# A transformer layer with routed experts: the guard's branch at the end, value products between the first sets, zeros multiplied during the first load

## The edit

Every engine now runs the attention pass without asking the flag, writes the output, and reads the flag at its program's end; only if the flag is 0 does it run the layer again over all keys (semaphore counts go on from the first pass, `since`). The value products move from the projections to between the first score sets, and into two other banks; half the squares and the bound move behind the projections. TensorE multiplies zeros while the first loads run. Loads are cut and ordered anew, and several inputs are laid out on the host so that a partition's row is contiguous. The written orders of all engines are rearranged.

```diff
+    WK_PARTS = ((0, 256), (256, 512), (512, 1024))
+    IDLE_MATMULS = 7
...
+        VALUE_DVE = (1, 2, 4)
-        TURN_DVE = (2, 10, 14)
+        TURN_DVE = (0, 1, 2, 3, 6, 12, 15)
-        SQ0 = 3
+        SQUARES_AFTER = {6: (0, 1), 9: (2, 3, 4), 12: (5, 6, 7)}
+        value_ps = (misc_ps, head_ps, misc_ps, head_ps, misc_ps, head_ps, misc_ps, misc_ps)
...
 # sync: the loads
-            for n in range(2):
-                sp.dma_start(wk_sb[:, n * 512:(n + 1) * 512], w_k[:, n * 512:(n + 1) * 512]).then_inc(ld_wk[n], 16)
-            sp.dma_start(x_sb[:], x.rearrange("b t d -> t b d")).then_inc(ld_x, 16)
-            sp.dma_start(wv_sb[:], w_v).then_inc(ld_wv, 16)
+            load_wk(0)
+            load_wk(1)
+            sp.dma_start(x_sb[:], x).then_inc(ld_x, 16)
+            load_wk(2)
+            sp.dma_start(wq_sb[:], w_q).then_inc(ld_wq, 16)
             load_ctx(0)
             load_ctx(1)
-            sp.dma_start(wq_sb[:], w_q).then_inc(ld_wq, 16)
+            sp.dma_start(wv_sb[:], w_v).then_inc(ld_wv, 16)
...
 # scalar
-            act.dma_start(ctxk_sb[:], ctx_t[:, :, 0:T].rearrange("b d k -> d b k")).then_inc(ld_ctxk, 16)
+            for n in range(2):
+                act.dma_start(ctxk_sb[:, 2 * n:2 * n + 2, :], ctx_k[:, 2 * n:2 * n + 2, :]).then_inc(ld_ctxk[n], 16)
...
+            def values_out(u):
+                b, hf = u // 2, u % 2
+                act.wait_ge(proj, N_PROJ + u + 1)
+                nc.scalar.activation(v_sb[:, b, 8 * hf:8 * hf + 8, :], value_ps[u][:].rearrange("p (h d) -> p h d", h=8),
+                                     ACT.Copy).then_inc(proj_act, 1)
...
             def common(attention):
                 if attention:
+                    square(8)
+                    square(9)
+                    values_out(0)
+                    square(10)
                     exps(0)
+                    square(11)
                     exps(1)
+                    square(12)
+                    values_out(3)
                     exps(2)
...
+            common(attention=True)
             masked_keys_vanish = read_flag(act)
-            with act.If(masked_keys_vanish == 1):
-                common(attention=True)
-            with act.Else():
+            with act.If(masked_keys_vanish == 0):
+                lap[0] = 1
+                act.wait_ge(ld_x, 32)
                 general()
                 common(attention=False)
...
 # tensor
+            pe.wait_ge(zero_done, 1)
+            for n in range(IDLE_MATMULS):
+                nc.tensor.matmul(misc_ps[:], blank[:, 0:P], blank[:], start=True, stop=True)
...
-            pe.wait_ge(ld_wv, 16)
-            for b in range(B):
-                for hf in range(2):
-                    nc.tensor.matmul(proj_bank(PROJ_V + 2 * b + hf), ctxk_sb[:, b, :], wv_sb[:, hf * 512:(hf + 1) * 512],
-                                     start=True, stop=True).then_inc(proj, 1)
...
+            def values(u):
+                b, hf = u // 2, u % 2
+                if u == 0:
+                    pe.wait_ge(ld_wv, 16)
+                take(value_ps[u], *value_left(u))
+                nc.tensor.matmul(value_ps[u][:], ctxk_sb[:, b, :], wv_sb[:, hf * 512:(hf + 1) * 512],
+                                 start=True, stop=True).then_inc(proj, 1)
...
             def common(attention):
                 if attention:
                     score_set(0, 0)
+                    values(0)
                     score_set(0, 1)
+                    values(1)
                     score_set(1, 0)
+                    values(2)
                     score_set(1, 1)
+                    values(3)
                     score_set(2, 0)
+                    turn_probs(0)
                     score_set(2, 1)
-                    turn_probs(0)
+                    values(4)
+                    turn_probs(1)
+                    values(5)
...
```

More of the change, by code:

```diff
@@ L227, in perceiver_layer @@
-        ld_wk = [sem(f"ld_wk{i}") for i in range(2)]
+        names = """ld_x ld_wv ld_wq ld_wo ld_attn ld_ffn1 ld_ffn2 stored consts_ident consts_done zero_done ln1_stats ln1_mv
+            ln1_var ln1_rstd ln1_out ln1_T xnT_ready proj proj_act proj_dve scores maxes probs_done sums rsums
+            scaled probs_T pt_act pt_dve headsT_ps headsT_done attn_ps x1_done ln2_stats ln2_mv ln2_var
+            ln2_rstd ln2_shift x1b_done ln2_T kq_ps K_done tq_done tk_done Q_done Q2_done K2_done QK2_done
+            K2V_done hb_done KV_done Kc_done KVc_done Krec_done SQ_done SQK2_done Oar_done Oma0_done K2O_done
+            S2_done Oma_done proj_ps x2_done ln3_stats ln3_mv ln3_var ln3_rstd ln3_shift ln3_T logits_ps
+            lmax_done lexp_done lrec_done probE_ps top_step sel_done selT_ps route_step gates_done h1_ps
+            gelu_done h2_ps ctx_squared w_squared ksum_done wsum_done bound_ps bound_step flag_ready g_room
+            g_ctx g_staged g_qk_ps g_qk g_scores_ps g_masked g_max g_values g_exp g_turned g_turned_sb g_pv
+            g_rec g_head""".split()
@@ L228, in perceiver_layer @@
+        ld_wk = [sem(f"ld_wk{i}") for i in range(len(WK_PARTS))]
+        ld_ctxk = [sem(f"ld_ctxk{i}") for i in range(2)]
         ld_ctx = [sem(f"ld_ctx{i}") for i in range(GUARD_LOADS)]
@@ L244, in left, with since, value_left @@
+        lap = [0]
+        def since(done):
+            return PASS_ENDS[done.name] if lap[0] else 0
         def left(j):
             return (proj_act, j // 3 + 1) if j % 3 == 0 else (proj_dve, j - j // 3)
-        TURN_DVE = (2, 10, 14)
+        VALUE_DVE = (1, 2, 4)
+        def value_left(u):
+            on_dve = sum(1 for k in range(u + 1) if k in VALUE_DVE)
+            return (proj_dve, PROJ_DVE + on_dve) if u in VALUE_DVE else (proj_act, PROJ_ACT + u + 1 - on_dve)
+        TURN_DVE = (0, 1, 2, 3, 6, 12, 15)
@@ L250, in turner @@
+        TURN_ACT = (4, 5, 7, 8, 9, 10, 11, 13, 14)
         def turner(i):
-            on_dve = sum(1 for k in range(i + 1) if k in TURN_DVE)
-            return (pt_dve, on_dve) if i in TURN_DVE else (pt_act, i + 1 - on_dve)
+            if i in TURN_DVE:
+                return pt_dve, since(pt_dve) + TURN_DVE.index(i) + 1
+            return pt_act, since(pt_act) + TURN_ACT.index(i) + 1
         def unit(i):
             return i // 4, i // 2 % 2, i % 2
-        WSUM_J = (14, 17)
-        BOUND_Q = 6
@@ L270, in perceiver_layer @@
+        bound_ps_bank = misc_ps
+        rows_ps = (misc_ps, misc_ps, misc_ps, head_ps)
+        turn2_ps = (misc_ps, misc_ps, misc_ps, misc_ps)
+        gate_ps = (misc_ps, misc_ps, misc_ps, misc_ps)
+        mix_ps = (misc_ps, head_ps, head_ps, misc_ps)
+        turn3_ps = (head_ps, head_ps, misc_ps, head_ps)
+        logit_ps = (head_ps, head_ps, misc_ps, head_ps)
+        picked_ps = (misc_ps, misc_ps)
         pick_ps = misc_ps
@@ L312, in _, with write_out @@
             sp.dma_start(wg_sb[:], w_g).then_inc(ld_attn, 16)
-            sp.dma_start(w1_sb[:], w_1.rearrange("e d f -> d e f")).then_inc(ld_ffn1, 16)
-            sp.dma_start(w2_sb[:], w_2.rearrange("e (c p) d -> p e c d", p=P)).then_inc(ld_ffn2, 16)
+            sp.dma_start(w1_sb[:], w_1).then_inc(ld_ffn1, 16)
+            sp.dma_start(w2_sb[:], w_2).then_inc(ld_ffn2, 16)
+            def write_out():
+                for b in range(B):
+                    sp.wait_ge(y_step[b], since(y_step[b]) + NE - PE_EXPERTS[b] + (1 if PE_EXPERTS[b] else 0))
+                sp.dma_start(out.rearrange("b t d -> t b d"), y_sb[:]).then_inc(stored, 16)
+            write_out()
             masked_keys_vanish = read_flag(sp)
             with sp.If(masked_keys_vanish == 0):
+                lap[0] = 1
+                sp.wait_ge(stored, 16)
+                sp.dma_start(x_sb[:], x).then_inc(ld_x, 16)
                 with sp.Fori(0, B) as b:
@@ L350, in _ @@
             nc.gpsimd.memset(Oma_sb[:, :, 0:1], 0.0).then_inc(Oma0_done, 1)
-            pool.wait_ge(ld_wk[0], 16)
-            pool.wait_ge(ld_wk[1], 16)
+            for n in range(len(WK_PARTS)):
+                pool.wait_ge(ld_wk[n], 16)
             pool.wait_ge(ld_wq, 16)
@@ L667, in common @@
                 if attention:
+                    turned(10)
+                norm2(1)
+                if attention:
                     turned(11)
+                heads_out(5)
+                if attention:
+                    turned(13)
                 post_input(1)
-                if attention:
-                    turned(12)
-                    turned(13)
                 post_key_gate(1)
@@ L743, in proj_bank @@
                 return score_ps[j % 4][:]
[L745 removed]
+            pe.wait_ge(zero_done, 1)
+            for n in range(IDLE_MATMULS):
+                nc.tensor.matmul(misc_ps[:], blank[:, 0:P], blank[:], start=True, stop=True)
             for c in range(IC):
[L747 to L759 removed]
+                room = proj_bank(c)
+                for n, (a, z) in enumerate(WK_PARTS):
+                    if c * P == a:
+                        pe.wait_ge(ld_wk[n], 16)
```

(158 more changed lines are left out.)

572 lines of the change are left out of this document (277 added, 295 removed).

## The computation

```python
x = x + xattn(_layernorm(x), ctx, ctx, w_q, w_k, w_v, w_o)    # causal softmax(q k' / 8) v, then w_o
x = x + attn(_layernorm(x), Wq1, bq1, Wk1, bk1, Wk2, bk2, Wproj, bproj)
x = x + ffn(_layernorm(x), Wg, W1, W2)

# attn: K = exp(linear(x, Wk1)); S = cumsum(K * x) / cumsum(K); Q = sigmoid(linear(x, Wq1))
#       O_ar = S * Q; O_ma = cumsum(K2 * E) * Q2, shifted by a token; linear(O_ar + O_ma, Wproj)
# ffn:  probs = softmax(x @ Wg); each expert takes its 64 best tokens, other tokens their best expert;
#       out = sum over e of gate_e * (gelu(x @ W1[e]) @ W2[e])
# scores = scores + (1 - mask) * -10000: a masked key counts only if the scores are very large
```

## Where the time went without the edit

| | |
|---|---|
| time, median of 3 | 121.71 us |
| the profiled execution's own time; its span | 121.1 us; 119.3 us |
| TensorE busy (share of the span) | 105.0 us (88%) |
| VectorE, ScalarE, GpSimd busy | 83.8, 75.8, 55.3 us |
| granted clock of TensorE | 1.0 in every slice |
| ScalarE, one square of 128x512 (16 of them) | 619 ns, and 0.19 us to read the sum |
| ScalarE, one exponential of 128x128 (64 of them) | 393 ns |
| GpSimd, one scaling of 128x512 (16 of them) | 1049 ns |
| output, from issue to landing | 2.8 us |

### Profiler output for the unedited kernel

How to read it: one execution, slowest core, us unless ns; L and a number is a source line. 1 busy time by engine, 2 the same in 40 slices (tenths; PEclk the granted TensorE clock), 3 DMA queues, 4 the chain that set the end, 5 groups by cost and what they waited for, 6 DMA issues and landing times.

```text
span 119.3 us, 2427 instructions
## 1 busy us (share of the span) xinstructions
PE 105.0 (88%) x812; PEld 80.6 (68%) x812; DVE 83.8 (70%) x230; ACT 75.8 (64%) x189; POOL 55.3 (46%) x117
## 2 busy tenths in 40 slices
PE   0399999997959999999989977999989999989970
PEld 0143544432636666978978956998979999979870
DVE  0049566977499797987699893488965379897840
ACT  4025889950298878859976243799996986233900
POOL 4036092100036636595389898879853000001940
PEclk9999999999999999999999999999999999999999
DMA  2999999992000000000000000000000000000003
GB/s 69 342 419 423 429 405 301 329 306 79 8 0 0 3 0 5 0 3 0 0 5 0 0 5 0 0 0 0 0 8 3 0 0 5 0 0 0 5 5 96
DMA packets 6320, 9.71 MB, mean 81 GB/s; under 512 B 544, under 2 KB 4768, under 8 KB 5792
## 3 DMA queue, kind: packets, MB, share of 16 engines
q1 hardware_dynamic: 5776, 9.25, 22.5%
q10 hardware_dynamic: 528, 0.26, 0.8%
HBM read 9.25 MB, written 0.26 MB: 80 GB/s over the span
## 4 chain that ended last, share of the span: by engine, by line
PE 48%; POOL 18%; DVE 17%; issue 6%; DMA 4%; ACT 3%; SPq 1%; POOLq 0%; DVEq 0%; ACTq 0%
PE score_ps L834 6%; PE score_ps L770 6%; PE score_ps L758 6%; DMA x_sb<-in_x 4%; PE score_ps L930 4%; PE turn_ps L845 4%; PE head_ps L855 3%; PE misc_ps L876 3%; DVE won L1360 3%; DVE work L1363 3%; PE score_ps L826 3%; ACT probs L534 3%; POOL rstd L366 2%; PE score_ps L749 2%; PE turn_ps L948 2%
## 5 line engine op out<-in xcount | busy, mean ns | idle before, releaser
L427 POOL TENSOR_TENSOR probs<-probs,rinv 128x512 f32<-128x512 f32 x16 | 16.7, 1049 | 18.3 <-DVE rinv L1251 18.3
L534 ACT ACTIVATE probs<-score_ps,negmax 128x128 f32<-128x128 f32 x64 | 17.7, 393 | 7.0 <-DVE negmax L1238 6.9
L930 PE MATMUL score_ps<-xfT,w_sb 128*128 128x128 f32 x128 | 17.0, 277 | 0.0
L930 PEld LDWEIGHTS score_ps<-xfT,w_sb 128*128 128x128 f32 x128 | 15.5, 192 | 0.0
L604 ACT ACTIVATE probs<-score_ps 128x512 f32<-128x512 f32 x16 | 9.4, 598 | 8.3 <-PE score_ps L930 8.2
L433 POOL TENSOR_SCALAR ctx_sb<-ident,gate 128x128 f32<-128x128 f32 x8 | 4.7, 609 | 19.1 <-DVE gate L1440 19.1
L749 PE MATMUL score_ps<-ctxk_sb,wk_sb 128*128 128x512 f32 x16 | 8.8, 698 | 5.3 <-DMA ctxk_sb<-in_ctx_t 5.0
L1238 DVE TENSOR_REDUCE negmax<-score_ps 128x4 f32<-128x512 f32 x16 | 10.6, 677 | 2.6 <-PE score_ps L834 2.5
L1249 DVE TENSOR_REDUCE rsum<-probs 128x4 f32<-128x512 f32 x16 | 10.8, 673 | 0.8 <-ACT probs L534 0.8
L834 PEld LDWEIGHTS score_ps<-kT_sb,qT_sb 64*128 64x128 f32 x128 | 8.1, 187 | 4.2 <-issue 4.2
L834 PE MATMUL score_ps<-kT_sb,qT_sb 64*128 64x128 f32 x128 | 10.6, 293 | 0.0
(11 more groups left out here) (182 smaller groups left out, 218.7 us busy)
## 6 DMA issues: line engine op xcount, KB each, us to landing
ctx_sb<-in_ctx SPq DMA_DIRECT2D x4, 1024.0 KB, 11.6
w_sb<-in_w SPq DMA_DIRECT2D x1, 1024.0 KB, 7.7
wk_sb<-in_w_k SPq DMA_DIRECT2D x2, 256.0 KB, 3.9
wv_sb<-in_w_v SPq DMA_DIRECT2D x1, 512.0 KB, 6.3
wq_sb<-in_w_q SPq DMA_DIRECT2D x1, 512.0 KB, 11.0
wo_sb<-in_w_o SPq DMA_DIRECT2D x1, 512.0 KB, 16.5
ctxk_sb<-in_ctx_t ACTq DMA_DIRECT2D x1, 256.0 KB, 4.2
x_sb<-in_x SPq DMA_DIRECT2D x1, 256.0 KB, 4.8
```

The lines of the kernel that those rows point to most:

```text
L427: nc.gpsimd.tensor_tensor(probs[:, i % PB], probs[:, i % PB], rinv[:, i, :].unsqueeze(2).to_broadcast([P, 4, T]), ALU.mult).then_inc(scale ...
L534: a = nc.scalar.activation(probs[:, i % PB, j, :], score_ps[i % 4][:, j * T:(j + 1) * T], ACT.Exp, bias=negmax[:, i, j:j + 1])
L930: mm = nc.tensor.matmul(score_ps[k % 2][:, (2 * e2 + f) * T:(2 * e2 + f + 1) * T], w1_sb[:, 2 * ep + e2, f * P:(f + 1) * P], xfT[:, b, :], ...
```

## A guess before measuring

TensorE was taken to set the time, busy for 105.0 of the profiled 119.3 us. The terms summed as 121.7 - 0.5 - 1.7 - 2.2 - 1.4 = 115.9 us, range 112.6 to 119.0.

## Measured

Faster: a run takes 2.5% less time than it did.

The kernel after takes 118.2 us (median of four runs, 117.78 to 118.35), the kernel before 121.28 us (median of four); the ratio is 0.9751, with a 95% interval of 0.9712 to 0.9789, from which one execution of 267.09 us is left out. The time forecast was 115.9 us in a range of 112.6 to 119.0; of the 5.8 us forecast as gain, about 3.0 came. The profiled execution of after took 118.2 us, with a span of 116.4 us (before: 121.1 and 119.3).

The account below looks back on a forecast made before the run.

Parts of the forecast that it names:

- the start: Before TensorE's first product, at 5.03 us: smaller first loads and longer rows may bring it forward by 0.5 us.
- the slow phase: First products, about four steps at half rate: multiplied zeros put this into the wait for data, saving 1.7 us.
- the handover: Projections to attention: the eight value products fill TensorE's waits for the last query copy and the exponentials, 2.2 us back.
- the middle: Between 60 and 75 us, TensorE behind GpSimd: earlier softmax and a shorter GpSimd queue bring back 1.4 of 1.9 us.
- the end: The tail, routing and store: left as it is, with no gain or loss forecast.
- the strongest way to end slower: First score sets: ScalarE's squares and value copies make it fall behind, some 8 us of waits, 124 us; slower: chance 0.05.

## Looking back

### Why the prediction was right in its direction and too large

The forecast was 115.9 us, a gain of 5.8; 118.2 us were measured, a gain of 3.0 us (ratio 0.9751, interval 0.9712 to 0.9789). The direction and the range held. Of the four terms the start came in full, the slow phase to about two thirds, the handover to under half and the middle not at all; and a term for the end was missing.

The main cause of the measured gain is the front: TensorE reaches the first scores 3.8 us sooner than before, after taking out the 6.87 us of value products that moved behind that point (19.00 us against 29.64 - 6.87 = 22.77). On the chain of waits, where the products do not overlap, it is 3.60 us: 0.56 from the earlier start, 1.81 from the keys (8.99 us before, 7.18 now, the wait for a bank included), 0.85 from the wait for the last query copy, and 0.38 from the guard's two bound products, which only moved. The kernel before, with only the zeros and two key copies moved ahead of the norm, took 119.29 us instead of 121.35. That is 2.1 us, two thirds of the change's gain. The other edits, the loads and the moved branch among them, were not run one by one; what they bring is read from the trace.

- **The start, 0.5 us forecast.** The first real product starts at 4.27 us instead of 5.03, 0.76 us sooner (0.6 on the chain of waits). The new loads allow more: with the zeros left out it started at 3.65 us, so the zeros take back about 0.6 us. Which of the changed loads does it, the smaller size, the order or the contiguous rows, was not tried.
- **The slow phase, 1.7 us forecast.** The forecast let the zeros cover it. They cover most of it: the first two key products take 2.07 us instead of 3.19 (4.27 to 6.34 us, before 5.03 to 8.22), so about 1.1 us came. Behind the zeros the first half-size steps still run at half rate, 0.42 and 0.35 us apart, before they come 0.22 us apart; in three other traces that begin with the same zeros the eight steps took 2.4 to 2.9 us. The forecast also missed a condition. With the zeros alone in the kernel before, the time was 121.05 instead of 121.35 us, because the sixth product then waits 0.78 us for a bank that VectorE copies out behind the norm. It takes the copies ahead of the norm, which the change had and the forecast did not name, to keep the gain.
- **What the zeros also hold.** With them left out of the kernel after, three of four runs took 121.3 to 121.5 us, all of the gain; the fourth took 118.77. In the traced one, of 121.54 us, the norm on VectorE had slipped into GpSimd's two squares of the weights, and took 4.39 us instead of 1.51. The forecast priced the zeros by TensorE's steps only.
- **The handover, 2.2 us forecast.** The step that failed is that the value products "are only moved", at their old length. Both waits of TensorE went, 0.9 us for the last query copy, which counts in the front, and 1.4 us for the exponentials. But between the score sets a product takes 1.05 us on the chain, as one block 0.86. The first weight load of such a product takes 0.19 us and starts only at the end of the short score steps (20.17 us, the last of them ending at 20.24), so it seems to stand open there; the difference has that size. Seven of the eight products stand so, 1.3 us in all, and about 0.9 of the 2.2 us is left.
- **The middle, 1.4 us forecast.** It did not come. TensorE's idle time from the first scores to the last sum fell from 4.6 us (86.07 less 81.48 busy) to 3.1 (92.90 less 89.81), by 1.5 us, which the wait for the exponentials alone accounts for. Between 50 and 80 us it is idle for 1.8 us, as it was for 1.9 between 60 and 75. That GpSimd would be relieved was right: it held 20.1 us of the chain of waits there before, and none now. But the chain now runs over ScalarE for 9.8 us, 3.8 of them three loads of its function tables, and TensorE's longest waits there are for VectorE (0.5 and 0.4 us). What would loosen it was not tried. So from the first scores on, 86.07 + 6.87 = 92.94 us became 92.90: the longer products (1.3 us) and the bound products that moved in (0.4) used up what the wait for the exponentials had cost.
- **The end, left as it was in the forecast.** It grew from 3.59 to 4.50 us. VectorE now loads the flag behind its last sum (0.9 us) and then jumps over the second pass (branch at 112.8, arrival at 116.1 us, while the output's queue was through at 115.5). Before, it jumped as well but loaded nothing there, and arrived with the output, at 118.9 us. The output itself took 3.1 us to land instead of 2.8. With the load put ahead of its last two sums, it arrived 0.5 us before the output's queue, and the end took 3.9 us; the time, 117.84 us, does not differ from 118.2 beyond the noise.

That ScalarE would fall behind with its squares, the strongest way to end slower, did not happen with the products between the sets. With them as one block it did: TensorE stood still for 2.0 us, its granted clock fell to 0.5, and the time was 121.84 us; with the squares ahead of the exponentials, 120.38. So the order of value products and squares guards against 2.2 to 3.6 us that the change itself would have opened; against the kernel before it gains the 0.9 us named above.

### What to carry to other kernels

Products that fill a wait have to be priced at the length that they have there, beside their new neighbours, and not at the one that they had in a block. Whether multiplied zeros have covered a slow phase is read from the spacing of the first real steps behind them, in more than one execution; and zeros that outlast the wait for data hold the first product back. A faster engine gains only up to the next buffer that another engine has yet to empty, so the copies that free buffers come first. And at the end of a program every engine's own way out counts: what can be loaded ahead of a last branch is loaded there, and each engine's arrival is read beside that of the output.

### What the runs showed of the hardware

- **Two engines, one after the other.** Four VectorE instructions of 128x128 that read and write on-chip memory (the norm) took 1.51 us by themselves, and 4.39 and 4.33 us where they met GpSimd's products of 128x1024 (1.89 us each). A VectorE copy from a matmul bank, 128x512, took 0.69 us at 11.27 us in the kernel after, in the middle of the same GpSimd products. The Trainium skill, "SBUF — State Buffer", section "Who interferes with whom", says that VectorE and GpSimd share a pair of ports, which one instruction holds to its end while the other engine stands still, and that `tensor_scalar` can be of the kind that takes it. The trace agrees: two of the four norm instructions lasted 2.03 and 1.93 us, about as long as a product of GpSimd.
- **The clock.** With the zeros and without, the granted clock reads 1.00 from the start, while the first steps of the kernel before came 0.85 us apart and later ones 0.43, and the first half-size steps of the kernel after 0.42 and later ones 0.22; there the clock's record does not show the slow phase, and the steps do. In the run with the block, TensorE stood still for 2.0 us, and then the clock reads 0.50, the lower level of 1.2 GHz; four transposes there take 1.11 us, and 0.66 us once it reads 1.00 again.
- **A long jump.** The branch over the second pass took TensorE's queue 3.55 us in the kernel after (from 111.6 to 115.2 us), and 3.39 us in the kernel before, over the branch not taken. The Trainium skill, "Runtime: NRT & Kernel Launch", section "Instruction fetch mechanics", says that a taken branch out of the instructions already fetched has to wait for a fetch of its target. Instruction transfers that begin during the jump (112.7 and 114.3 us in the kernel after) fit that; no run here took the jump out.
